# A decoder layer in fp32: rows of q and k zeroed on ScalarE in pieces, gate weights high and low in one stationary operand

**Trace summary.** The page is one execution under the profiler, slowest core; times in us unless marked ns, Lnnn a source line. Parts: engine busy times, 40 slices in busy tenths (PEclk is TensorE's granted clock), DMA queues, the critical chain, the costliest instruction groups (busy, mean ns, idle before and its releaser), DMA issues.

```text
span 653.2 us, 21459 instructions
## 1 busy us (share of the span) xinstructions
PE 608.2 (93%) x8338; PEld 570.8 (87%) x8338; DVE 477.2 (73%) x1133; ACT 386.2 (59%) x853; POOL 372.5 (57%) x404
## 2 busy tenths in 40 slices
PE   2887999999989899789999999999999999999997
PEld 2666887777788798789999999999999999999997
DVE  8786488786656888878778686677777777777672
ACT  3573557776766776556768467474456456455432
POOL 5221198898677797894645445545545545643333
PEclk9899899998999999999999999999999999999999
DMA  9653344354466442220212201101101101100000
GB/s 236 176 127 100 77 108 129 82 148 104 114 178 189 156 153 66 74 89 17 91 42 82 74 17 57 42 18 42 41 3 41 40 0 40 40 16 1 17 18 34
DMA packets 79719, 50.27 MB, mean 77 GB/s; under 512 B 23048, under 2 KB 79632, under 8 KB 79632
## 3 DMA queue, kind: packets, MB, share of 16 engines
q1 hardware_dynamic: 79632, 49.07, 26.8%
HBM read 23.88 MB, written 12.58 MB: 56 GB/s over the span
## 4 chain that ended last, share of the span: by engine, by line
PE 66%; DVE 10%; issue 9%; ACT 5%; SPq 4%; POOL 4%; DMA 1%; POOLq 0%; DVEq 0%; ACTq 0%
PE banks L726 52%; PE banks L848 4%; PE banks L779 4%; PE banks L866 2%; POOL f_hT_lo L2087 2%; PE banks L884 2%; SPq L593 2%; ACT L1287 1%; SPq L578 1%; DVE p_xn L1602 1%; DMA attn_scratch<-h_wn 1%; DVE m_hT_lo L1656 1%; DVE h_sm L1645 1%; ACT m_g L1287 1%; DVE f_hs L1827 1%
## 5 line engine op out<-in xcount | busy, mean ns | idle before, releaser
L2087 POOL TENSOR_TENSOR f_hT_lo<-f_hs,f_hT_hi 128x512 fp32r<-128x512 f32 x64 | 87.4, 1366 | 112.9 <-ACT f_hT_hi L1400 112.8
L2103 POOL TENSOR_TENSOR h_rh<-h_ms,mhalf 128x16 f32<-128x16 f32 x32 | 94.2, 2953 | 0.4
L1827 DVE SCALAR_TENSOR_TENSOR f_hs<-banks,nbic,f_h 128x256 f32<-128x256 f32 x128 | 54.6, 478 | 47.4 <-PE banks L726 47.4
L726 PE MATMUL banks<-woT_hi,f_hT_lo 128*128 128x256 f32 x256 | 74.5, 291 | 0.3 <-POOL f_hT_lo L2087 0.3
L726 PE MATMUL banks<-f_adT_hi,lbT_lo 128*128 128x256 f32 x256 | 73.0, 285 | 0.6 <-DVE f_adT_lo L1815 0.6
L726 PE MATMUL banks<-f_adT_hi,lbT_hi 128*128 128x256 f32 x256 | 71.7, 280 | 0.0
L726 PE MATMUL banks<-f_xT_hi,wiT_lo 128*128 128x256 f32 x256 | 71.7, 280 | 0.0
L726 PE MATMUL banks<-f_adT_lo,lbT_hi 128*128 128x256 f32 x256 | 71.6, 280 | 0.0
L726 PE MATMUL banks<-f_xT_lo,wiT_hi 128*128 128x256 f32 x256 | 71.5, 279 | 0.0
L726 PE MATMUL banks<-f_xT_hi,wiT_hi 128*128 128x256 f32 x256 | 71.5, 279 | 0.0
L726 PE MATMUL banks<-woT_hi,f_hT_hi 128*128 128x256 f32 x256 | 71.1, 278 | 0.0
(11 more groups left out here) (268 smaller groups left out, 1974.4 us busy)
## 6 DMA issues: line engine op xcount, KB each, us to landing
h_qk<-p_qk SPq DMA_DIRECT2D x64, 128.0 KB, 2.8
xin<-in_x_dram SPq DMA_DIRECT2D x16, 256.0 KB, 3.1
h_v<-p_v SPq DMA_DIRECT2D x128, 32.0 KB
attn_scratch<-h_wn SPq DMA_DIRECT2D x16, 256.0 KB, 2.7
m_w<-attn_scratch SPq DMA_DIRECT2D x16, 256.0 KB, 3.7
m_x<-in_x_dram SPq DMA_DIRECT2D x16, 256.0 KB, 3.0
x_scratch<-m_y SPq DMA_DIRECT2D x16, 256.0 KB, 2.6
c_x<-x_scratch SPq DMA_DIRECT2D x16, 256.0 KB, 2.7
```

Of the source, the lines that this page charges most:

```text
L726: ins = pe.matmul(acc, left(a), right(b), start=first and n == 0, stop=last and n == 2, skip_group_check=skip)
L1827: ins = dve.scalar_tensor_tensor(out=f_hs[:, j % 2, c * T:(c + 1) * T], in0=bank[HB[j]][:, c * T:(c + 1) * T], scalar=nbic[:, f:f + 1], in ...
L2087: pool.tensor_tensor(lo, f_hs[:, j % 2], hi.bitcast(F32), ALU.subtract).then_inc(f_hlo, 1)
L2103: pool.tensor_tensor(h_rh[:, H * i:H * i + H], h_ms[:, H * i:H * i + H], mhalf[:, 0:H], ALU.pow).then_inc(h_rhd, 1)
```

**Timings so far.**

- time, median of 3 runs: 655.89 us (653.71 to 657.14)
- profiled execution: time, span: 654.88 us, 653.2 us
- busy in the span: TensorE, VectorE, ScalarE, GpSimd: 93%, 73%, 59%, 57%
- TensorE busy in 0 to 45 us: 28.40 us
- granted clock of TensorE in 0 to 45 us, in 400 to 628 us: 0.92, 1.00
- first high parts of weights on ScalarE: start, four of them together: 9.02 us, 2.73 us
- low parts of the first two weight blocks on VectorE, eight operations together: 2.89 us
- low parts of the first x on VectorE, two operations: 1.28 us
- a 128x512 pass of ScalarE out of PSUM: 0.60 us
- addition of the gate bias to the logits on VectorE, one per unit: 0.165 us

**Computes.**

```python
# x: 16 x 256 x 256, ctx: 16 x 256 x 128, all float32
x = x + attn(layernorm(x))               # per token: rms, q, k, v of 16 heads x 16; elu(q), elu(k);
                                         # heads x heads mix per token, rms, rms, W1, gelu, W2
x = x + cross(layernorm(x), ctx)         # softmax attention of 256 queries to 256 context rows
h = layernorm(x)
logits = h @ gate_w.T + gate_b           # 8 experts
scores = softmax(logits)                 # the two largest count
inter_e = h @ wi.T + bi + (h @ lora_A[e].T) @ lora_B[e].T
x = x + sum_e gate_e * (relu(inter_e) @ wo.T + bo)
```

**Change tried.**

- The three memsets at the head of GpSimd's program go. ScalarE zeroes the part of slot 0 above the raw weights (2,560 elements a partition) and the first 2,048 of slot 1 ahead of everything else, and the first 1,536 of slot 0 once the raw weights are turned, behind the high parts of v's weights. GpSimd keeps a memset of the last 2,048 of slot 1, behind q and k of the first pair; the DMAs of the second pair wait for it.
- On ScalarE the high parts of v's weights come behind those of the first x, no longer ahead of them.
- The gate's weights (8 columns) stand high in columns 0 to 95 and low in columns 96 to 127 of one tile; low and high x are multiplied by that tile, 4 matmuls per unit in place of 6, and VectorE adds the two groups of logits in one operation more. `gwT_raw` gets a place of its own.

```diff
 EX, R = 8, 16
+GW = 32
...
         lbT = pair("lbT", [P, FF])
-        gwT, gwT_raw = pair_over("gwT", [P, KD, P])
+        gwT = sb("gwT", [P, KD, P], F32R)
...
             lb_set = sb("lb_set", [P, FT, EX, R], F32, a)
+            gwT_raw = sb("gwT_raw", [P, KD, P], F32, a)
...
-        for weight, came in ((laT, laT_raw), (gwT, gwT_raw)):
-            jobs.append((blocks(came, 0, 0, 1) + blocks(came, 1, 0, 1), weight, None, None))
+        jobs.append((blocks(laT_raw, 0, 0, 1) + blocks(laT_raw, 1, 0, 1), laT, None, None))
+        jobs.append((blocks(gwT_raw, 0, 0, 1) + blocks(gwT_raw, 1, 0, 1), [gwT[:, :, 0:P - GW], gwT[:, :, P - GW:P]], ("gate",), None))
...
                 return part[:, at[1]:at[1] + 2, :].rearrange("p a b -> p (a b)")
+            if at[0] == "gate":
+                return part
...
                 return turned.rearrange("p (c h e) -> p c h e", c=2, e=HD)
+            if at is not None and at[0] == "gate":
+                return turned.rearrange("p (k c) -> p k c", k=KD)[:, :, 0:P - GW]
...
 
-        CLEARED = 5
+        CLEARED, ZEROED = 3, 3
...
 
+        RAW, HALF = KD * D * N_QKV, 2048
+        cleared_rows = [h_qk[:, slot].rearrange("p h t -> p (h t)") for slot in range(2)]
...
                             apart(sp)
                         if b == 0 and not u.has(1):
+                            sp.wait_ge(s_zeroed, ZEROED)
+                            apart(sp)
+                        if b == 0 and u.has(1) and not u.has(2):
                             sp.wait_ge(s_cleared, CLEARED)
                             apart(sp)
                         sp.wait_ge(p_fin, nth(u, 4, 2 * b + 2))
...
-                for n, w in enumerate((gwT, laT)):
+                for p in (1, 0):
                     for k in range(KD):
-                        ins = product(pe, bank[1][:, n * T:(n + 1) * T], lambda p: w[p][:, k, :],
-                                      lambda p: f_xT[u.slot][p][:, k, :], k == 0, k == KD - 1)
+                        pe.matmul(bank[1][:, 0:T], gwT[:, k, :], f_xT[u.slot][p][:, k, :],
+                                  start=p == 1 and k == 0, stop=p == 0 and k == KD - 1)
+                for k in range(KD):
+                    ins = product(pe, bank[1][:, T:2 * T], lambda p: laT[p][:, k, :],
+                                  lambda p: f_xT[u.slot][p][:, k, :], k == 0, k == KD - 1)
                 ins.then_inc(f_la, 1)
...
             act.wait_ge(s_const, 1)
             act.activation(identb[:, :], identf[:, :], ACT.Copy)
+
+            def zeroed(rows):
+                act.activation(rows, identf[:, 0:1].broadcast_to([P, rows.shape[1]]), ACT.Copy, scale=0.0).then_inc(s_zeroed, 1)
+
+            zeroed(cleared_rows[0][:, RAW:])
+            zeroed(cleared_rows[1][:, 0:HALF])
             act.wait_ge(s_w["g1"], 16)
...
 
-            high_parts(0, 4)
+            high_parts(0, 2)
             go(0, p_split(0), p_split(1))
+            high_parts(2, 4)
+            act.wait_ge(s_turn, QKV)
+            zeroed(cleared_rows[0][:, 0:RAW])
             lambda_exps()
             go(0, p_exps(0))
             high_parts(4, 5)
...
                     dve.wait_ge(s_whi, n + 1)
                     turned, hi = from_bank(turned_job(n), blks, at), target(dst[0], at).bitcast(F32)
-                    if k is None:
+                    if at is not None and at[0] == "gate":
+                        dve.tensor_tensor(dst[1], turned[:, :, 0:GW], hi[:, :, 0:GW], ALU.subtract).then_inc(s_wlo, 1)
+                    elif k is None:
                         dve.tensor_tensor(target(dst[1], at), turned, hi, ALU.subtract).then_inc(s_wlo, 1)
                     else:
...
-            LINKS = 10
+            LINKS = 11
...
             def f_shift(u):
                 chain["n"] = 0
                 dve.wait_ge(f_lturned, nth(u, 1, 1))
-                link(u, dve.tensor_tensor(f_lg[:, :, :], bank[1][:, 0:TT * P].rearrange("p (i e) -> p i e", i=TT)[:, :, 0:EX],
+                logits = bank[1][:, 0:TT * P].rearrange("p (i e) -> p i e", i=TT)
+                link(u, dve.tensor_tensor(f_lg[:, :, :], logits[:, :, P - GW:P - GW + EX],
                                           gbrow[:, :].rearrange("p (o e) -> p o e", o=1).broadcast_to([P, TT, EX]), ALU.add))
+                link(u, dve.tensor_tensor(f_lg[:, :, :], logits[:, :, 0:EX], f_lg[:, :, :], ALU.add))
                 link(u, dve.tensor_reduce(f_mx[:, :], f_lg[:, :, :], AX_X, ALU.max))
                 dve.tensor_tensor(f_sh[:, :, :], f_lg[:, :, :],
                                   f_mx[:, :].rearrange("p (i o) -> p i o", o=1).broadcast_to([P, TT, EX]),
...
 
-            weights = KD * D * N_QKV
-            head_rows = [flat(h_qk[:, slot]) for slot in range(2)]
-            pool.memset(head_rows[0][:, weights:], 0.0).then_inc(s_cleared, 1)
             go(0, p_rstds)
-            pool.memset(head_rows[1], 0.0).then_inc(s_cleared, 1)
-            pool.wait_ge(s_turn, QKV)
-            pool.memset(head_rows[0][:, 0:weights], 0.0).then_inc(s_cleared, 1)
             go(1, p_rstds)
             go(0, p_final(0), p_final(1))
             adapters_set()
             go(0, p_final(2), p_final(3))
+            pool.memset(cleared_rows[1][:, HALF:], 0.0).then_inc(s_cleared, 1)
             go(2, p_rstds)
             go(1, p_final(0), p_final(1))
```

More of the change, by code:

```diff
@@ L247, in decoder @@
         s_w = {k: sem("w_" + k) for k in ("g1", "qkv", "inner", "late", "fold", "small", "rows", "cross")}
-        s_const, s_cleared = sem("const_made"), sem("const_cleared")
+        s_const, s_cleared, s_zeroed = sem("const_made"), sem("const_cleared"), sem("head_rows_zeroed")
         s_set = sem("gate_cleared_adapters_set")
```

**After the run.** The edit saved 0.79% of the run time.

The changed kernel takes 649.1 us (median of 6 runs, 647.04 to 651.78). The kernel before, run beside it, takes 654.18 us (6 runs, 650.86 to 657.14). The ratio is 0.9921, with a 95% interval of 0.9896 to 0.9946: faster by 5.2 us (0.0079 x 654.18), with an interval of 3.5 to 6.8 us. The profiled execution took 647.04 us, with a span of 645.3 us.

The account below looks back on a forecast made before the run. A chain of single steps was taken to bound the first 20 us, TensorE the long gate stage. 655.9 - 3.3 (start) - 3.5 (gate) = 649.1; forecast 649 us, range 645.5 to 653, with 0.82 for faster by over 0.5%.

Parts of the forecast that it names:

- the sum: Whole kernel: 655.9 less 3.3 us for the start and 3.5 us for the gate gives 649.1 us.
- The wait at the start: First normalisation on VectorE: 5.86 us beside GpSimd's zeroing; without it, x normalised at about 9.5, 4.2 us earlier than 13.67.
- measure of the free case: VectorE's four normalisations of the next x, taken as having GpSimd free: 1.69 us, against 5.86 for the first x.
- The start's term: First 20 us: first projection at 14.4 and not 17.73, after the weights' high parts on ScalarE; 3.3 us less.
- The gate's term: Long stage with TensorE full: two matmuls fewer in each of 16 units, 0.12 us apart, 3.8 us; counted as 3.5.
- The way to slower that was named: Added addition with wait (0.25 us, 4 in all) delays VectorE; last memset delays second unit's rows: 657.5 us; slower 0.05.
- 4,608 elements a partition: ScalarE's new zeroing before 9.02: at 0.6 us per 512, about 5.4 us from 2.4, done near 7.8.

**Why the prediction was right, and where it was not.**

The forecast was 649 us from 655.9, and 649.1 us was measured. That the two agree to 0.1 us is partly luck: the kernel before took 654.18 us beside the changed one, so the change is worth 5.2 us (3.5 to 6.8) and not the 6.8 us of the sum.

**The main cause.** Two gains add up: at the start VectorE no longer waits for GpSimd's zeroing, and TensorE, full late in the loop, has two matmuls fewer per unit. Changed alone, the start gave a ratio of 0.9961 (2.6 us, 0.5 to 4.6) and the gate 0.9952 (3.1 us, 0.8 to 5.4); their product is 0.9913, the whole change measured 0.9921. Which of the two is the larger the intervals don't tell.

**The wait at the start: right.** The prediction said that the first normalisation on VectorE is long because GpSimd zeroes beside it. The kernel before shows how, when its timeline is cut finer:

```profile
7.73 3.51 POOL L2119 MEMSET h_qk<- 128x4096 f32 x1
...
11.18 1.38 POOL L2121 MEMSET h_qk<- 128x1536 f32 x1
```

```profile
7.81 4.89 DVE L1602 TENSOR_SCALAR p_xn<-xin,p_mv,p_rs 128x256 f32<-128x256 f32 x1 [1.57 <-POOL p_rs L2007]
...
12.63 1.04 DVE L1602 TENSOR_SCALAR p_xn<-xin,p_mv,p_rs 128x256 f32<-128x256 f32 x3
```

Not all four operations run slowly: the first, issued 0.08 us after the first memset, ends only at 12.70, when the second memset is over at 12.56; the other three then take 1.04 us together. It is a wait for the whole of both memsets. The Trainium skill, page "SBUF — State Buffer", section "Who interferes with whom", names tensor_scalar among the operations of VectorE that can enter a 2-port mode, and says of that mode against GpSimd that whoever issues first gets the shared pair of ports for the whole instruction, and the other blocks fully. The trace agrees in the blocking, with 4.89 us for an operation that takes some 0.35 us (1.38 us for four) when GpSimd is free; which mode the operation ran in no row shows.

The prediction's measure of the free case, 1.69 us for the four operations of the next x, was not quite one: GpSimd ran a copy until 26.87 and a scaling from 27.00 beside them. Beside an idle GpSimd four take 1.38 us, at 45.57 in the kernel before. The 0.3 us changed nothing, as the weights' high parts set the start of the first projection.

In the kernel before with that one memset of 3.51 us moved out of the way, and ScalarE left as it was, the normalisation took 1.38 us, the projection started at 14.82 us and the ratio was 0.9956. With 5.46 us of further memsets put behind it instead, in the kernel before, the projection started 4.89 us later and the ratio was 1.0079. With the memset put back into the changed kernel it started 1.96 us later again, at 16.45, but the time did not show it (0.9926, interval 0.9895 to 0.9958); that lag is too small for the spread of the runs. So what shows that the start reaches the end is the three other kernels: the start alone, the one memset moved, the further memsets.

**The start's term: right where it was worked out, not settled at the end.** The first projection was put at 14.4 us, by the time from the weights' high parts on ScalarE, and came at 14.49, 5.39 us behind them; in two other kernels with the short normalisation it came 5.39 us behind them too. That the whole 3.3 us would reach the end was taken without a price for what could use it up: the start alone gave 2.6 us, and its interval of 0.5 to 4.6 us holds 3.3 as well. In the profiled pair one can see part of the lead go. Before the last six matmuls of the second pair's projection the changed kernel leads by 3.69 us (its masks of the first scores start at 44.51 against 48.20). Then those six run at half the pace; the first three are:

```profile
46.92 0.80 PE L737 MATMUL banks<-p_xT_hi,wqkvT_lo 128*128 128x512 f32 x1 [1.89 <-DVE h_sm L1670]
47.51 0.63 PE L737 MATMUL banks<-p_xT_lo,wqkvT_hi 128*128 128x512 f32 x1
47.94 0.63 PE L737 MATMUL banks<-p_xT_hi,wqkvT_hi 128*128 128x512 f32 x1
```

The same three in the kernel before:

```profile
50.61 0.50 PE L726 MATMUL banks<-p_xT_hi,wqkvT_lo 128*128 128x512 f32 x1 [1.86 <-DVE h_sm L1645]
50.95 0.39 PE L726 MATMUL banks<-p_xT_lo,wqkvT_hi 128*128 128x512 f32 x1
51.18 0.40 PE L726 MATMUL banks<-p_xT_hi,wqkvT_hi 128*128 128x512 f32 x1
```

They follow at 0.43 us and not at 0.23, and the stretches of the changed kernel (columns as above) show the granted clock at its half (0.50, 1.2 of 2.4 GHz):

```profile
48.00:50.00 2.00, 2.00 (x7) 1.51 (x6) 0.55 (x5) 0.07 (x1) 0.95 (x2) 0.50 0.71 173
```

By the next masks the lead is 2.10 us (56.21 against 58.31). The kernel before had its own half-speed stretch in the first projection (a step of 0.42 to 0.43 us between matmuls from 18.32 to 20.02), where the changed kernel steps at 0.23:

```profile
18.00:20.00 2.00, 2.00 (x5) 1.54 (x6) 2.00 (x7) 0.00 (x0) 0.00 (x0) 0.50 1.14 326
```

So such a stretch came later instead of early. What starts one is open: both kernels had waited for the masks just before, 1.89 and 1.86 us, and only one slowed down.

**The gate's term: right in kind, somewhat large.** The sum took 3.5 us of the 3.8 us that 32 matmuls at 0.12 us make. Between the first gate and the last, 2.7 us came through in the changed kernel and 2.3 us with the gate alone. Late in the loop a step fell from 23.17 to 22.96 us, almost the whole of two matmuls. From the third gate to the last, 13 steps with 3.1 us of matmuls saved, by the starts of the addition of the bias the kernel before takes 317.5 us (303.24 to 620.70), the changed one 314.9 (298.00 to 612.92) and the one with the gate alone 314.6 (299.98 to 614.61): 2.5 to 2.8 us. For the first units nothing can be read. TensorE isn't full there (160.82 of 170 us from 230 to 400 in the kernel before), and the step from the first gate to the second lies between 20.38 and 21.26 us over the seven kernels, whichever gate they have. Counting all 16 units as if TensorE were full in each is the likely error, but the time of the gate alone, 3.1 us (0.8 to 5.4), does not exclude 3.5.

**The way to slower that was named** (the added addition holds up VectorE's later work, the late memset delays the second pair) did not come, but half of it is in the trace. The added addition pushes the subtraction of the gate's maximum (`f_sh`) back by 0.2 us. In the kernel before, it started at 531.97, ahead of a GpSimd operation at 532.16, and took 0.26 us. In the changed kernel it starts 0.02 us behind that operation and is through only when GpSimd is:

```profile
525.25 1.30 POOL L2114 TENSOR_TENSOR f_hT_lo<-f_hs,f_hT_hi 128x512 fp32r<-128x512 f32 x1
...
525.27 1.31 DVE L1782 TENSOR_TENSOR f_sh<-f_lg,f_mx 128x16 f32<-128x16 f32 x1
```

Its median over the units went from 0.26 to 1.31 us, so the addition of 0.175 us costs VectorE some 1.2 us per unit and not the 0.25 us that the prediction feared; from 400 to 600 us VectorE is busy for 159.47 us where it was 148.82. TensorE is full there in both (199.50 of 200 us), and the late steps were still shorter by 0.21 us: the cost lies off the path. GpSimd's memset at 27.81, 1.81 us long, was over at 29.62, and the second pair's transfers into `h_qk` were issued only from 40.48.

**What to carry to other kernels.**

When an operation takes several times as long as the same operation elsewhere in the trace, look at what GpSimd does beside it, and cut the timeline fine enough to see whether one instance waits or all are slow; a fill that nobody needs yet belongs behind the chain or on another engine. A small high and low operand that leaves the array's columns empty can stand in one stationary tile, and the matmuls saved count almost in full in the steps in which TensorE is full. An operation added on VectorE can cost more than its own time when it moves the next one behind a GpSimd operation. Size each gain by its part alone: the whole time can agree with a forecast whose base and gain were both off.

**What the runs showed of the hardware that was not expected.**

- The blocked operation of VectorE lost a second time. In the kernel before, GpSimd's next memset began at 11.18, as the first ended, and VectorE's operation waited on to 12.70; in the kernel with the gate alone that next memset began only at 11.73, and VectorE got two operations through from 7.81 to 11.70 before it waited again. It need not lose each time: with the further memsets, back to back, the first operation waited for two of them, to 14.74, and was through at 14.88, although the third had begun at 14.68.
- A short pass of ScalarE is a poor measure for a long one. The prediction put 4,608 elements a partition at 0.6 us per 512, 5.4 us in all; they took 4.12. One pass of 2,560 elements took 2.32 us and one of 1,536 took 1.49, and from these two an estimate is 0.81 ns an element and 0.25 us a pass. It isn't that SBUF is the faster destination: a pass of 512 elements takes 0.63 us from SBUF to SBUF and 0.60 us out of PSUM.
- Half-speed stretches of TensorE move between kernels. Counted over the 128x512 projection matmuls of one execution each, 22 ran at half pace (0.58 us or more each, where others take 0.39 to 0.51) in the kernel before, 19 in the changed one, 8 with the gate alone, 10 with the start alone, 21 with the one memset moved, 6 with the memset put back and 31 with the further memsets, at about 0.2 us each. The kernel before and the one with the gate alone, with the same start, differ by 14 of them, some 2.8 us (an estimate), and by 3.6 us at the first gate. That could be a part of the spread of single runs (648.96 to 659.06 us for the kernel before), but no experiment tests it.
